# A cross-attention and FFN kernel: the split of the first FFN weights in other slots, row norms behind a reciprocal, and a reordered tail

### What does this kernel compute?

```python
# x: 4 x 256 x 128 (rows), context: 4 x 512 x 96; 16 heads of 64, all float32
def xattn(x, context, Wq, Wk, Wv, Wo, bo):
    q, k, v = x @ Wq, context @ Wk, context @ Wv          # split into 16 heads of 64
    sim = einsum('bhid,bhjd->bhij', q, k) * 64 ** -0.5
    return merge_heads(einsum('bhij,bhjd->bhid', softmax(sim), v)) @ Wo + bo

def ffn(t, w1, b1, w2, b2, gamma, beta):                  # the router's weights are set to expert 0 alone
    y = t + relu(t @ w1[0] + b1[0]) @ w2[0] + b2[0]
    return layernorm(y, eps=1e-5) * gamma + beta

x = x + xattn(layernorm(x), ctx, ...)
x = x + ffn(layernorm(x), ...)
```

### Which lines change?

- The copy that makes w1_hi moves from slot 6 to slot 9, and the subtraction that makes w1_lo from slot 7 to slot 10; both now stand behind the residual of the rows instead of ahead of the statistics.
- In the slots with p = 3 of batches 1 to 3 (u = 11, 19, 27), VectorE applies the row norms of both tiles behind the low half of the keys and the first reciprocal, instead of ahead of them, and takes the second reciprocal ahead of the third row maximum.
- In the tail TensorE does two of the eight pairs of the second tile's output projection, then the last pair of the first tile's, and then the second tile's values (before: second tile's values, last pair of the first tile's projection, then the second tile's).
- In the tail VectorE adds eps to the variance; GpSimd is left with the power.

```diff
+            def power(ve, rs, t, s_eps, s_rstd, n):
+                pool.wait_ge(s_eps, n)
+                nc.gpsimd.tensor_tensor(rs[:, t:t + 1], ve[:, t:t + 1], neghalf[:, t:t + 1], ALU.pow).then_inc(s_rstd, 1)
...
             for t in range(TT):
-                rstd2(LAST, t)
+                power(ve2, rs2, t, ln2_eps, ln2_rstd, LAST * TT + t + 1)
             pool.wait_ge(t_made, LAST * TT + TT)
             for t in range(TT):
                 biases_of_rows(LAST, t)
             for t in range(TT):
-                rstd(ve3, rs3, mv3, slice(t, t + 1), ln3_aggr, LAST * TT + t + 1, ln3_eps, ln3_rstd, LAST + t + 1)
+                power(ve3, rs3, t, ln3_eps, ln3_rstd, LAST + t + 1)
...
+            def add_eps(ve, mv, t, aggr, s_aggr, s_eps):
+                dve.wait_ge(s_aggr, aggr)
+                nc.vector.tensor_scalar(ve[:, t:t + 1], mv[:, t, 1:2], EPS, None, ALU.add).then_inc(s_eps, 1)
...
                 if u + 2 == UNITS:
                     keep_y(LAST - 1)
-                if fb >= 0 and p == TT_SLOT:
-                    norm2(fb, 0)
-                    norm2(fb, 1)
                 if u == 0:
                     row_rden(1, 0)
                 if u + 2 < UNITS:
                     keep_k_lo(u + 2)
                 if more and u > 0:
                     row_rden(u + 1, 0)
+
+                rows_slot = fb >= 0 and p == TT_SLOT
+                if rows_slot:
+                    norm2(fb, 0)
+                    norm2(fb, 1)
+                    row_rden(u + 1, 1)
                 if more:
                     row_max(u + 1, 2)
 
-                if more and u != 1:
+                if more and u != 1 and not rows_slot:
                     row_rden(u + 1, 1)
                 keep_transposed(u, 1, ptr_hi if more else score_bank[3])
...
                 if more:
                     row_rden(u + 1, 3)
-
-                if u == 6:
-                    dve.wait_ge(ld_ffn, 3 * 16)
-                    nc.vector.tensor_copy(w1_hi[:, :], w1_sb[:, :]).then_inc(w1_hi_made, 1)
-                if u == 7:
-                    dve.wait_ge(w1_hi_made, 1)
-                    low_half(w1_lo[:, :], w1_sb[:, :], w1_hi[:, :], w1_lo_made)
                 if u in (1, 3, 9):
                     dve.wait_ge(ld_x1, 16)
                     g = (1, 3, 9).index(u) + 1
                     stats1(g * TT, g * TT + TT)
                 if fb >= 0 and p in OUT_SLOTS:
                     residual(fb, p - OUT_SLOTS[0], rows_bank)
+
+                if u == 9:
+                    dve.wait_ge(ld_ffn, 3 * 16)
+                    nc.vector.tensor_copy(w1_hi[:, :], w1_sb[:, :]).then_inc(w1_hi_made, 1)
+                if u == 10:
+                    dve.wait_ge(w1_hi_made, 1)
+                    low_half(w1_lo[:, :], w1_sb[:, :], w1_hi[:, :], w1_lo_made)
...
-            residual(LAST, 0, tail_wo_bank[0])
-            norm2(LAST, 0)
-            residual(LAST, 1, tail_wo_bank[1])
-            norm2(LAST, 1)
+            for t in range(TT):
+                residual(LAST, t, tail_wo_bank[t])
+                add_eps(ve2, mv2, t, LAST * TT + t + 1, ln2_aggr, ln2_eps)
+                norm2(LAST, t)
...
                 dve.wait_ge(y_made, LAST + t + 1)
                 stats(st3, mv3, y_sb, t, ln3_stats, ln3_aggr, LAST * TT + t)
+                add_eps(ve3, mv3, t, LAST * TT + t + 1, ln3_aggr, ln3_eps)
...
             pe.wait_ge(lo_kept, 2 * u + 1)
             pe.wait_ge(hi_kept, 2 * u + 1)
             tail_values(0)
+            out_project(LAST, 1, tail_wo_bank[1], range(2))
+            pe.wait_ge(tail_attn, 1)
+            out_project(LAST, 0, tail_wo_bank[0], (PAIRS - 1,))
             pe.wait_ge(lo_kept, 2 * u + 2)
             pe.wait_ge(hi_kept, 2 * u + 2)
             tail_values(1)
-            pe.wait_ge(tail_attn, 1)
-            out_project(LAST, 0, tail_wo_bank[0], (PAIRS - 1,))
-            out_project(LAST, 1, tail_wo_bank[1], range(PAIRS - 1))
+            out_project(LAST, 1, tail_wo_bank[1], range(2, PAIRS - 1))
             pe.wait_ge(tail_attn, 2)
             out_project(LAST, 1, tail_wo_bank[1], (PAIRS - 1,))
```

### What did one profiled run look like?

How to read it: one execution, slowest core, us unless ns; L and a number is a source line. 1 busy time by engine, 2 the same in 40 slices (tenths; PEclk the granted TensorE clock), 3 DMA queues, 4 the chain that set the end, 5 groups by cost and what they waited for, 6 DMA issues and landing times.

```text
span 246.4 us, 6558 instructions
## 1 busy us (share of the span) xinstructions
PE 237.6 (96%) x2522; PEld 177.5 (72%) x2522; DVE 189.1 (77%) x476; ACT 193.0 (78%) x481; POOL 183.2 (74%) x226
## 2 busy tenths in 40 slices
PE   7889999999999999999999999999999999999993
PEld 3365777777667787778777877777877777878872
DVE  1598788888898769778888679787788678866545
ACT  3699988888988669998799668999699668996521
POOL 1858999999979677988589675955588764955963
PEclk9999999999999999999999999999999999999999
DMA  6960100040000010000001000000000000000000
GB/s 172 282 185 3 24 3 0 3 100 0 0 3 3 12 25 0 3 0 3 0 3 39 17 3 3 3 0 3 3 0 4 21 3 1 4 0 3 3 21 21
DMA packets 6142, 5.98 MB, mean 24 GB/s; under 512 B 640, under 2 KB 4736, under 8 KB 6112
## 3 DMA queue, kind: packets, MB, share of 16 engines
q1 hardware_dynamic: 5440, 4.26, 6.4%
q0 software_dynamic: 560, 1.11, 2.1%
q10 hardware_dynamic: 112, 0.20, 0.4%
HBM read 3.93 MB, written 0.52 MB: 18 GB/s over the span
## 4 chain that ended last, share of the span: by engine, by line
PE 84%; DVE 6%; POOL 5%; DMA 2%; ACT 2%; issue 1%; POOLq 0%; DVEq 0%
PE pv_bank L868 22%; PE score_bank L838 16%; PE ptr_lo L855 12%; PE score_bank L876 4%; PE score_bank L772 4%; POOL probs L307 3%; PE proj_bank L821 2%; DVE negmax L610 2%; PE pv_bank L814 2%; PE proj_bank L810 2%; PE proj_bank L809 2%; PE pv_bank L815 2%; DMA x_sb<-in_x 2%; PE score_bank L773 2%; PE score_bank L774 2%; PE ptr_hi L855 2%
## 5 line engine op out<-in xcount | busy, mean ns | idle before, releaser
L307 POOL TENSOR_TENSOR probs<-probs,rden 128x512 f32<-128x512 f32 x125 | 128.2, 1045 | 44.4 <-DVE rden L615 40.7
L462 ACT ACTIVATE probs<-score_bank,negmax 128x512 f32<-128x512 f32 x128 | 87.9, 687 | 9.8 <-DVE negmax L610 5.3
L610 DVE TENSOR_REDUCE negmax<-score_bank 128x1 f32<-128x512 f32 x128 | 84.4, 680 | 5.6 <-PE score_bank L838 5.4
L868 PE MATMUL pv_bank<-probsT,values 128*64 128x256 f32 x496 | 60.3, 385 | 0.0
L468 ACT ACTIVATE probsT<-ptr_lo 128x512 f32<-128x512 f32 x63 | 37.4, 593 | 23.1 <-PE ptr_lo L855 22.5
L625 DVE COPY probsT<-ptr_hi 128x512 f32<-128x512 f32 x63 | 42.9, 681 | 14.5 <-PE ptr_hi L855 14.5
L855 PEld LDWEIGHTS ptr_lo<-ident,probs 64*128 64x128 f32 x504 | 38.1, 139 | 17.3 <-issue 13.1
L855 PE MATMUL ptr_lo<-ident,probs 64*128 64x64 f32 x504 | 42.8, 225 | 1.4 <-ACT values L458 0.6
L868 PEld LDWEIGHTS pv_bank<-probsT,values 128*64 128x64 f32 x496 | 32.8, 136 | 15.5
L855 PE MATMUL ptr_hi<-ident,probs 64*128 64x64 f32 x504 | 43.0, 225 | 0.0
L855 PEld LDWEIGHTS ptr_hi<-ident,probs 64*128 64x128 f32 x504 | 38.1, 139 | 0.5
(11 more groups left out here) (194 smaller groups left out, 390.1 us busy)
## 6 DMA issues: line engine op xcount, KB each, us to landing
ctx_sb<-in_ctxT SPq DMA_DIRECT2D x1, 576.0 KB, 7.6
wq_sb<-in_Wq SPq DMA_DIRECT2D x2, 256.0 KB, 5.0
wo_sb<-in_Wo SPq DMA_DIRECT2D x1, 512.0 KB, 8.0
w_sb<-in_w SPq DMA_DIRECT2D x2, 256.0 KB, 7.3
wk_sb<-in_Wk SPq DMA_DIRECT2D x2, 192.0 KB, 5.0
wv_sb<-in_Wv SPq DMA_DIRECT2D x2, 192.0 KB, 5.3
x_sb<-in_x SPq DMA_DIRECT2D x1, 384.0 KB, 6.2
ctx_hi<-ctx_hi POOLq DMA_DIRECT2D x3, 128.0 KB, 2.4
```

Of the source, the lines that this page charges most:

```text
L307: nc.gpsimd.tensor_tensor(probs[:, u % 2, i, :], probs[:, u % 2, i, :], rden[:, u % 2, i:i + 1].to_broadcast([P, NK]), ALU.mult).then_inc( ...
L462: nc.scalar.activation(probs[:, u % 2, i, :], score_bank[i][:, :], ACT.Exp, bias=negmax[:, u % 2, i:i + 1], accum_out=den[:, u % 2, i:i + ...
L610: nc.vector.tensor_reduce(negmax[:, u % 2, i:i + 1], score_bank[i][:, :], AX_X, ALU.max, negate=True).then_inc(maxed, 1)
L868: ins = nc.tensor.matmul(pv_bank[cols(h, DH), 0:NQ], values[:, kt, c:c + DH], probsT[:, u % 2, h, kt, :], start=(kt == 0), stop=(kt == KT ...
```

### What were the times without the change?

| | us |
|---|---|
| median of 3 runs | 248.66 |
| lowest, highest | 248.27, 248.96 |
| profiled execution: its own time | 248.26 |
| profiled execution: span in the trace | 246.4 |

### What was expected?

The prediction took the loop to be bound by TensorE and summed 0.45 us (w1 split), 0.15 us (row slots) and 0.1 us (tail) to a gain of 0.7 us: 247.95 us, range 247.3 to 248.7.

### Did it help?

New time over old: 1.0052, so slower.

The changed kernel takes 249.90 us in the median against 248.44 us for the kernel before on the same chip: the ratio is 1.0052, with a 95% interval of 1.0041 to 1.0063, so it is 1.0 to 1.6 us slower. The profiled execution has a span of 247.9 us.

What follows compares the result with a forecast made beforehand.

Steps and rivals of the forecast that it cites:

- TensorE bounds the loop, and only what makes it wait counts: Loop: TensorE holds 84% of the chain of waits and rarely idles; other engines' work counts only where TensorE waits.
- The w1 split in slots 6 and 7 slows GpSimd's multiplies and makes TensorE wait; moved, it gives 0.45 us: Slots 6 and 7: moving the split to slots 9 and 10 recovers 0.45 of 0.57 us of TensorE's waiting.
- In the slots with row norms the multiplies start 0.5 us earlier and bring 0.15 us; the low half of the transposed rows, 0.3 us later, still precedes the scores: Three row slots: TensorE waits only about 0.07 us for the multiplies, hence 0.15 us in all; later row maxima cost nothing.
- The forecast's 0.3 us: Row slots: the low half of the transposed rows comes 0.3 us later, yet just precedes the scores.
- The tail gives 0.1 us: Tail: second residual loses about 0.1 of 0.20 us of issue; eps on VectorE saves under 0.1 us a tile.
- the forecast 0.4: Tail: the first tile's residual comes 0.4 us earlier, as 0.87 us of values work passes behind it.
- The other side that the forecast named: Row slots and slot 11: late low half and delayed row maxima, 0.3 us four times, ending at 249.2 us; slower: 0.08.
- Its other part: Slot 11: the moved w1 subtraction delays the row maxima, one of four losses of 0.3 us.

Runs made afterwards that it cites:

- the split alone: Only the move of the w1 copy and subtraction to slots 9 and 10, on the kernel before: 247.98 us, ratio 0.9975.

### Why was the prediction wrong?

The forecast was 247.95 us, a gain of 0.7 us; the kernel took 249.90 us, 1.3 us more than before by the ratio.

**Main cause.** In the three slots in which VectorE applies the second layer norm to two row tiles (the row norms; slots 11, 19 and 27), the new order lets the first reciprocal start GpSimd's 128x512 multiply just before VectorE's second row norm, and that norm is then blocked until the multiply is over: it took 1.07 us instead of 0.34. What VectorE does behind it in that slot is late: the third row maximum by 0.75 us, the low half of the transposed rows by 0.54 us, and TensorE's scores and the second transposes of the next slot are late. The slots around each row norm grew by 0.49, 0.45 and 0.48 us, 1.42 us together. With this part of the change alone on the kernel before, it took 250.13 us against 248.70; with this part undone and the rest kept, 248.13; and with VectorE's order kept but GpSimd made to wait until both norms were done, the norms took 0.59 us together again and the kernel 248.38. The last one shows that it is the overlap and not the order that costs: the order alone explains 0.23 of the 1.42 us.

The Trainium skill, "SBUF — State Buffer", section "Who interferes with whom", has the pair of ports to SBUF (the on-chip memory of the operands) that VectorE and GpSimd share held by whichever issues first, with the other fully blocked for the whole instruction, and lists `tensor_scalar` among the VectorE operations that can take the pair. The trace agrees: the norm ended 0.09 us behind the end of the 1.06 us multiply that had started 0.08 us ahead of it, while the reciprocal and the row maxima, which read one column or the matmul results in PSUM, kept their 0.15 and 0.67 us beside multiplies.

**Step by step.**

- *TensorE bounds the loop, and only what makes it wait counts.* Right: outside eight stretches between neighbouring slots, no stretch of the loop moved by more than 0.04 us.
- *The w1 split in slots 6 and 7 slows GpSimd's multiplies and makes TensorE wait; moved, it gives 0.45 us.* Right in sum: four multiplies went from 4.48 to 4.04 us, the subtraction from 1.15 to 0.66 us, and the time from slot 7's first score product to slot 9's from 13.11 to 12.67 us. With the move alone the kernel took 247.98 us, ratio 0.9975. The forecast laid too much of it on the subtraction: the first transposes, which waited 0.19 us for the multiplies, started at 67.30 us, before the subtraction did at 67.54. What held them goes with the copy a slot earlier: with it gone, four multiplies there took 4.20 us instead of 4.38, and those behind the bias addition started 0.18 us earlier against the slot's first score product.
- *In the slots with row norms the multiplies start 0.5 us earlier and bring 0.15 us; the low half of the transposed rows, 0.3 us later, still precedes the scores.* This is the step that failed. The first multiply did start 0.55 us earlier (93.60 against 94.15 us), and the next transposes started 0.08 us earlier against the slot's first score product, as forecast. But the second multiply came only at 94.90, because its reciprocal stood behind the blocked norm, the low half was 0.54 us later, and the scores waited up to 0.2 us for it in each slot. The forecast's 0.3 us has no room for a norm of 1.07 us, though the earlier reciprocal is precisely what starts GpSimd. With the multiply held until both norms were done, the low half came 5.84 us behind the slot's first score product, against 5.67 in the kernel before and 6.24 in the changed one: with norms of 0.59 us it was 0.17 us late, within the 0.3, and the scores did not wait for it. The forecast used the end of such an overlap around slot 7 as a gain and did not ask for it where the change creates one.
- *The tail gives 0.1 us.* It did not; the end stayed where it was. Counted from the first score product of the last unit, VectorE's first residual started at 10.49 us instead of 10.76, which is 0.27 us earlier and not the forecast 0.4; its second at 12.67 us instead of 12.79, the second tile's norm at 14.36 instead of 14.55, and the last result was done at 20.28 instead of 20.43. But the two additions of eps stand on VectorE ahead of the first tile's result, which the forecast had named as a cost, and the store of that result was issued at 20.05 instead of 19.92; the second store is issued behind it, at 20.43 instead of 20.46. With and without the tail, the kernels that keep the moved split took 248.13 and 247.98 us, with overlapping intervals.

The other side that the forecast named, the low half arriving too late in each slot with row norms, is what happened, priced at 0.3 us a slot and reached by another way; it measured 0.47 us a slot in the mean. Its other part, the subtraction in slot 10 delaying the row maxima of slot 11, did not happen: the subtraction took 0.66 us, and those row maxima started 0.89 us behind the slot's first score product in both kernels.

These two sums, -0.44 and +1.42 us, make 0.98 us, just under the lower edge of the measured 1.0 to 1.6. In the profiled executions the first score product came between 10.55 us (the kernel before) and 11.39 us (the split alone), with a wait for the first key weights in the changed kernel that the kernel before did not have. The latest of these starts belongs to the kernel with the lowest median, so it varies from one execution to the next; whether it adds to the median of the changed kernel stays open.

### What carries over to other kernels?

Before an operation with operands in SBUF is moved on VectorE, look at what GpSimd does at its new place, and above all at what the instruction in front of it releases on GpSimd: a reciprocal that starts a 1 us multiply should be the last thing ahead of operations on PSUM or of single columns, not ahead of SBUF-to-SBUF work. Price such an operation at its own time beside an idle GpSimd, and add the rest of GpSimd's instruction beside a busy one; these runs show it for the row norms (0.34 against 1.07 us) and, in part, for the w1 subtraction (0.66 against 1.15 us). A change with several parts is best read slot by slot: here the 32 starts of the first score products in two traces separate a gain of 0.44 us from a loss of 1.42.

### What did the hardware show that was not expected?

- The blocked operation is as long as the other's rest, not longer in proportion: 0.34 us of work became 1.07 us, ending 0.09 us behind the 1.06 us multiply, in each of the three row slots.
- A gap of 0.24 us decides: the first norm, started at 93.44 us, 0.16 us ahead of the multiply, took its usual 0.33 us, and the second, started at 93.68, was held for all of it.
